# Two attention stages: mask rows inside the stacks of the second, single q and k products with swapped copies in the first

## The edit

In the masked attention, the rows 72 to 124 of the stacks, which no part used, now hold the mask for the first 128 queries: row by row the distinct mask patterns over the keys in the k stack, and for each query a 1 in the row of its pattern in the q stack. The maxima move to rows 125 to 127, and the score product by query now spans 128 rows. The identity-and-mask product stays for the second tile of queries and keys alone. The two first stacks are filled with copies of a table in place of memsets; the third is filled by two DMAs from the first, and from the third sequence on a further DMA per sequence sets the three maxima rows of the q stack to zero, for which TensorE waits. In the rotated attention, q and k are one product each, and the halves of the partitions are swapped while they are evacuated, in three instructions in place of one.

```diff
 
+def mask_rows(mask):
+
+    first, last = 9 * HD, P - 3
+    q_rows, k_rows = np.zeros((P, SEQ), np.float32), np.ones((P, SEQ), np.float32)
+    k_rows[first:last] = 0
+    kinds, kind = np.unique(mask[:P], axis=0, return_inverse=True)
+    assert len(kinds) <= last - first
+    k_rows[first:first + len(kinds)] = kinds
+    q_rows[first + kind.reshape(-1), np.arange(P)] = 1
+    return q_rows, k_rows
+
+
...
     MASKED = not rope
+    MAXROW, SQ_ROWS = (P - PARTS, P) if MASKED else (96, 96)
...
     if MASKED:
-        first_key = [int(np.flatnonzero(~allowed[i * P:(i + 1) * P].all(0))[0]) for i in range(KT)]
-        end_query = [int(np.flatnonzero(~allowed[:, i * P:(i + 1) * P].all(1))[-1]) + 1 for i in range(KT)]
+        first_key = int(np.flatnonzero(~allowed[P:2 * P].all(0))[0])
+        end_query = int(np.flatnonzero(~allowed[:, P:2 * P].all(1))[-1]) + 1
...
         k = sems(nc, own, "lp xn xtp xt stats power qp qe kp ke vp ve rot full p0 p1 rest p2 put0 put1 got0 got1 got2 zero vz bias sq mx ms0 ms1 "
-                          "mtp0 mtp1 mc0 mc1 maxed0 maxed1 clear st ex pv oc to rs nm tu tc out xa", f"{name}_")
-        put, got = (k["put0"], k["put1"]), (k["got0"], k["got1"], k["got2"])
+                          "mtp0 mtp1 mc0 mc1 maxed0 maxed1 clear st ex pv oc to rs nm tu tc out xa wipe0 wipe1 wipe2 zr", f"{name}_")
+        put, got, wiped = (k["put0"], k["put1"]), (k["got0"], k["got1"], k["got2"]), (k["wipe0"], k["wipe1"], k["wipe2"])
+        zero_rows = nc.dram_tensor(f"{name}_zero_rows", (PARTS, HEADS * SEQ), BF16, kind="Internal").ap() if MASKED else None
...
 
-        def pe_project(pe, b, ws, done):
-            for n, wt in enumerate(ws):
-                ins = nc.tensor.matmul(misc[:, n * SEQ:(n + 1) * SEQ], wt[:], m.xt[:, b, PAD:], start=(n == 0), stop=True,
-                                       skip_group_check=True)
-            ins.then_inc(done, 1)
-
         def pe_q(pe, b):
-            pe_project(pe, b, (a.wq1, a.wq2) if rope else (a.wq1,), k["qp"])
+            nc.tensor.matmul(misc[:, 0:SEQ], a.wq1[:], m.xt[:, b, PAD:], start=True, stop=True).then_inc(k["qp"], 1)
...
             pe.wait_ge(k["qe"], b + 1)
-            pe_project(pe, b, (a.wk1, a.wk2) if rope else (a.wk1,), k["kp"])
+            nc.tensor.matmul(misc[:, 0:SEQ], a.wk1[:], m.xt[:, b, PAD:], start=True, stop=True).then_inc(k["kp"], 1)
...
                 pe.wait_ge(got[r], GOT * (b // STACKS + 1))
+                if MASKED and b >= 2:
+                    pe.wait_ge(wiped[r], 16 * (b // STACKS + 3 if r == 2 else b // STACKS))
...
                 bank = ps[:, slot(unit) + c, :].rearrange("p (g t) -> p g t", g=2)
-                if MASKED:
-                    lo, hi = first_key[i], key_end[i]
+                by_product = MASKED and i == 1
+                if by_product:
+                    lo, hi = first_key, key_end[i]
...
                     h = GS * j + 2 * c + g
-                    ins = nc.tensor.matmul(bank[:, g, 0:key_end[i]], q_stack[0:MAXROW, r, h, i * P:(i + 1) * P],
-                                           k_stack[0:MAXROW, r, h, 0:key_end[i]], start=(g == 0 and not MASKED), stop=True,
+                    ins = nc.tensor.matmul(bank[:, g, 0:key_end[i]], q_stack[0:SQ_ROWS, r, h, i * P:(i + 1) * P],
+                                           k_stack[0:SQ_ROWS, r, h, 0:key_end[i]], start=(g == 0 and not by_product), stop=True,
...
                 bank = ps[:, slot(unit) + c, :].rearrange("p (g t) -> p g t", g=2)
-                if MASKED:
-                    hi = end_query[i]
-                    nc.tensor.matmul(bank[:, :, lo:hi], m.identb[:], a.mask_k[:, i:i + 1, lo:hi].to_broadcast([P, 2, hi - lo]),
+                by_product = MASKED and i == 1
+                if by_product:
+                    hi = end_query
+                    nc.tensor.matmul(bank[:, :, P:hi], m.identb[:], a.mask_k[:, i:i + 1, P:hi].to_broadcast([P, 2, hi - P]),
...
                     ins = nc.tensor.matmul(bank[:, g, lo:], k_stack[:, r, h, i * P:(i + 1) * P], q_stack[:, r, h, lo:],
-                                           start=(g == 0 and not MASKED), stop=True, skip_group_check=True)
+                                           start=(g == 0 and not by_product), stop=True, skip_group_check=True)
...
             sp.wait_ge(put[b % 2], PUT * (b // 2 + 1))
-            if b < STACKS:
+            if b < (STACKS - 1 if MASKED else STACKS):
                 sp.wait_ge(k["clear"], 2 * (r + 1))
+            elif b < STACKS:
+                sp.wait_ge(k["clear"], 2)
...
                          k_dram[b % 2].rearrange("a c d h t -> (a c d) (h t)")).then_inc(got[r], 16)
+            if MASKED and b >= 2:
+                sp.dma_start(q_stack[MAXROW:P, r, :, :].rearrange("p h t -> p (h t)"), zero_rows).then_inc(wiped[r], 16)
+
+        def sp_mask_rows(sp, r):
+            sp.dma_start(q_stack[STACK:MAXROW, r, :, :].rearrange("p h t -> p (h t)"),
+                         q_stack[STACK:MAXROW, 0, :, :].rearrange("p h t -> p (h t)")).then_inc(wiped[r], 16)
+            sp.dma_start(k_stack[STACK:P, r, :, :].rearrange("p h t -> p (h t)"),
+                         k_stack[STACK:P, 0, :, :].rearrange("p h t -> p (h t)")).then_inc(wiped[r], 16)
...
                 if rope:
-                    nc.vector.tensor_tensor(raw[:, b, n, :], misc, a.turns, ALU.mult).then_inc(evacuated, 1)
+                    nc.vector.tensor_tensor(raw[:, b, n, 0:SEQ], misc[:, 0:SEQ], a.turns[:, 0:SEQ], ALU.mult)
+                    nc.vector.tensor_tensor(raw[0:P // 2, b, n, SEQ:], misc[P // 2:P, 0:SEQ], a.turns[0:P // 2, SEQ:], ALU.mult)
+                    nc.vector.tensor_tensor(raw[P // 2:P, b, n, SEQ:], misc[0:P // 2, 0:SEQ], a.turns[P // 2:P, SEQ:],
+                                            ALU.mult).then_inc(evacuated, 1)
...
             if r < STACKS - 1 and i % 4 < 2:
-                ins = nc.vector.memset(q_stack[:, r, half, :].bitcast(F32), 0.0)
+                ins = nc.vector.tensor_copy(q_stack[:, r, half, :], a.mask_q[:, 0:1, :].to_broadcast([P, HALF, SEQ]))
...
             elif r < STACKS - 1:
-                ins = nc.vector.memset(k_stack[:, r, half, :].bitcast(F32), PAIR_OF_ONES)
+                ins = nc.vector.tensor_copy(k_stack[:, r, half, :], a.mask_k[:, 0:1, :].to_broadcast([P, HALF, SEQ]))
...
         def sp_first(sp):
+            if MASKED:
+                sp.wait_ge(k["clear"], 1)
+                sp.dma_start(zero_rows, q_stack[MAXROW:P, 0, :, :].rearrange("p h t -> p (h t)")).then_inc(k["zr"], 16)
+                sp.wait_ge(k["zr"], 16)
...
                 gets(1)
+                if MASKED:
+                    sp_mask_rows(sp, 2)
...
                             act.wait_ge(k["p0"], b - 1)
-                        nc.scalar.activation(raw[:, b % 2, n, :], misc, ACT.Copy).then_inc(evacuated, 1)
+                        nc.scalar.activation(raw[:, b % 2, n, 0:SEQ], misc[:, 0:SEQ], ACT.Copy)
+                        nc.scalar.activation(raw[0:P // 2, b % 2, n, SEQ:], misc[P // 2:P, 0:SEQ], ACT.Copy)
+                        nc.scalar.activation(raw[P // 2:P, b % 2, n, SEQ:], misc[0:P // 2, 0:SEQ], ACT.Copy)\
+                            .then_inc(evacuated, 1)
...
                     pool_parts(pool, 1)
-                    if MASKED:
-                        clear_stack(STACKS - 1)
...
     mask = np.where(allowed_pairs(), 0, NEG).astype(np.float32)
+    q_rows, k_rows = mask_rows(mask)
     same = np.arange(P) % PG
     d.update({
-        "a1_wq1": wq[straight].T, "a1_wq2": wq[crossed].T, "a1_wk1": wk[straight].T, "a1_wk2": wk[crossed].T,
+        "a1_wq1": wq[straight].T, "a1_wk1": wk[straight].T,
...
         "head_rows": (np.arange(P)[:, None] // MHD == np.arange(MH)[None, :]).astype(np.float32),
-        "mask_q": mask.reshape(2, P, SEQ).transpose(1, 0, 2),
-        "mask_k": mask.T.reshape(2, P, SEQ).transpose(1, 0, 2),
+        "mask_q": np.stack([q_rows, mask[P:]], axis=1),
+        "mask_k": np.stack([k_rows, mask.T[P:]], axis=1),
...
```

More of the change, by code:

```diff
@@ L93 @@
     "tables": "mask_q mask_k m_mask",
-    "late": "gate lora_b wi wi_b wo a1_wq1 a1_wq2 a1_wk1 a1_wk2 a1_wv a1_wo a1_turns a2_wq a2_wk a2_wv a2_wo a2_bq "
+    "late": "gate lora_b wi wi_b wo a1_wq1 a1_wk1 a1_wv a1_wo a1_turns a2_wq a2_wk a2_wv a2_wo a2_bq "
             "head_rows m_q m_k m_v m_o m_bqkv m_gb m_gate sort_before",
@@ L146, in load_weights @@
     a1, a2 = w.a1, w.a2 = Net(), Net()
-    a1.wq1, a1.wq2, a1.wk1, a1.wk2, a1.wv, a1.wo = (late(f"a1_{n}", DIM) for n in "wq1 wq2 wk1 wk2 wv wo".split())
+    a1.wq1, a1.wk1, a1.wv, a1.wo = (late(f"a1_{n}", DIM) for n in "wq1 wk1 wv wo".split())
     a1.turns = late("a1_turns", 2 * SEQ)
@@ L1171, in attention @@
     STACK = PARTS * PARTS * HD
-    MAXROW = 96
     PAIR_OF_ONES = (127 * 128 * 65537 - 127 * 2 ** 23) / 2.0 ** 23 + 1.0
@@ L2627, in lay_out @@
     straight = (np.r_[0:HD:2, 1:HD:2][:, None] + HD * np.arange(HEADS)).reshape(-1)
```

(1 more changed line is left out.)

## What the kernel has to compute

```python
# first attention, per head
x1, x2 = x[..., 0::2], x[..., 1::2]
q = concat(x1 * cos - x2 * sin, x1 * sin + x2 * cos)      # the same for k
attn = softmax(q @ k.T / sqrt(8)); out = attn @ v
...
# second attention, per head
chunk = pos // 100
allowed = (chunk[None, :] <= chunk[:, None]) | (pos[None, :] <= pos[:, None] + 50)
scores = where(allowed, q @ k.T, finfo.min)
```

## Baseline

| What | Value |
|---|---|
| median of three runs | 1174.3 us (1172.8 to 1179.13) |
| the profiled execution's own time | 1178.28 us |
| its span | 1177.0 us |
| TensorE (PE) busy | 902.4 us, 77% |
| VectorE (DVE) busy | 790.0 us, 67% |
| ScalarE (ACT) busy | 519.4 us, 44% |
| GpSimd (POOL) busy | 521.1 us, 44% |
| score products of the first attention start | 445.6 us |
| last score product by query of the second | 972.0 us |

### One profiled run, no edit

One profiled execution on the slowest core, in us unless ns is written; L12 is line 12 of the kernel. 1 busy time (PEld: TensorE's weight loads), 2 busy tenths in 40 slices (PEclk: granted clock), 3 DMA queues, 4 the chain that ended last, 5 costly groups with the idle time before them and its releaser, 6 DMA issues. The chain is left out here.

```text
span 1177.0 us, 17881 instructions
## 1 busy us (share of the span) xinstructions
PE 902.4 (77%) x6006; PEld 556.7 (47%) x6006; DVE 790.0 (67%) x1652; ACT 519.4 (44%) x1014; POOL 521.1 (44%) x411
## 2 busy tenths in 40 slices
PE   3798888687883885888887948954888988884993
PEld 1233343333562363555544638832555664463981
DVE  6799999997246458777747766456766654775335
ACT  2777767441322311555566732220344445772220
POOL 2598989894033525454002036753221201112672
PEclk9898989798997897899998988975799998997997
DMA  6532413203700014434203011213524310001122
GB/s 232 189 119 72 134 56 123 68 1 95 191 2 1 1 50 112 123 83 107 73 2 143 2 39 42 53 46 94 136 69 122 84 43 2 1 1 45 44 47 79
DMA packets 69952, 86.02 MB, mean 73 GB/s; under 512 B 5696, under 2 KB 57896, under 8 KB 67176
## 3 DMA queue, kind: packets, MB, share of 16 engines
q1 hardware_dynamic: 66920, 78.84, 23.2%
q0 software_dynamic: 2944, 6.04, 1.9%
HBM read 65.30 MB, written 19.14 MB: 72 GB/s over the span
## 5 line engine op out<-in xcount | busy, mean ns | idle before, releaser
L1600 DVE TENSOR_REDUCE at_max<-psum 128x4 f32<-128x1024 f32 (+1 forms) x128 | 147.6, 1163 | 85.6 <-PE psum L1278 85.4
L1692 ACT ACTIVATE at_e<-psum 128x1024 f32<-128x1024 f32 (+1 forms) x128 | 122.8, 960 | 102.7 <-PE psum L1305 102.1
L456 POOL TENSOR_TENSOR h_state<-h_state,c_rows 128x1024 f32<-128x1024 f32 x64 | 151.5, 2383 | 19.3 <-DVE h_state L539 17.7
L539 DVE TENSOR_TENSOR_SCAN h_state<-psum,h_state 128x1024 f32<-128x1024 f32 x64 | 144.4, 2282 | 1.9 <-ACT psum L734 0.4
L288 POOL TENSOR_TENSOR ln_rstd<-ln_var_eps,minus_half 128x4 f32<-128x4 f32 x37 | 39.5, 1068 | 219.4 <-DVE ln_var_eps L281 219.4
L598 PE MATMUL psum<-h_state,ident 128*128 128x512 f32 x256 | 125.5, 621 | 1.6 <-POOL h_state L456 1.5
L734 ACT ACTIVATE psum<-delta,pack_early 128x510 f32<-128x510 f32 x128 | 82.4, 679 | 55.7 <-DVE h_state L539 55.5
L1305 PE MATMUL psum<-at_q_stack,at_k_stack 128*128 128x256 bf16 (+1 forms) x512 | 81.1, 271 | 7.5 <-DVE at_max L1600 7.3
L1278 PE MATMUL psum<-at_k_stack,at_q_stack 96*128 96x256 bf16 (+1 forms) x512 | 84.9, 282 | 1.3 <-DMA at_k_stack<-at_k_parts 1.3
L2336 ACT ACTIVATE ex_h_t<-psum 128x512 f32<-128x512 f32 x46 | 27.5, 598 | 126.3 <-PE psum L2249 126.3
L1319 PE MATMUL psum<-at_e,at_v 128*32 128x256 f32 (+1 forms) x1024 | 78.7, 381 | 0.5 <-ACT at_v L1707 0.3
(11 more groups left out here) (328 smaller groups left out, 2134.5 us busy)
## 6 DMA issues: line engine op xcount, KB each, us to landing
c_rows<-bc_rows_scratch SPq DMA_DIRECT2D x32, 512.0 KB, 4.0
at_k_parts<-at_qk_parts SPq DMA_DIRECT2D x48, 192.0 KB, 6.4
at_q_stack<-at_q_parts SPq DMA_DIRECT2D x48, 192.0 KB
at_k_stack<-at_k_parts SPq DMA_DIRECT2D x16, 576.0 KB
toeplitz<-kernel_scratch SPq DMA_DIRECT2D x8, 1024.0 KB, 11.2
b_rows<-bc_rows_scratch SPq DMA_DIRECT2D x20, 256.0 KB, 5.2
e_w<-in_m_w_dram SPq DMA_DIRECT2D x2, 2048.0 KB, 10.3
at_q_parts<-at_qk_parts SPq DMA_DIRECT2D x16, 192.0 KB, 3.9
```

The costliest lines, as they stand in the source:

```text
L456: nc.gpsimd.tensor_tensor(h, h, cs[:, n:n + 1, :].to_broadcast([P, CH, BANK]), ALU.mult)\
L539: nc.vector.tensor_tensor_scan(h, decay_banks(unit).rearrange("p c t -> p (c t)"), h, 0.0, ALU.mult, ALU.add).then_inc(s["ss_h"], 1)
L1600: nc.vector.tensor_reduce(mx[:, i, GS * j:GS * j + GS], slot_heads(("sq", s, i))[:, :, 0:key_end[i]], AX.X, ALU.max).then_inc(k["mx"], 1)
L1692: nc.scalar.activation(e[:, s % 2, i, :, lo:], slot_heads(unit)[:, :, lo:], ACT.Exp, scale=SCALE).then_inc(k["ex"], 1)
```

## Forecast, written ahead of the run

The prediction took TensorE to set the pace in both attentions. It summed 8.5 (second attention) + 2 (first) - 1 (start of the second) = 9.5 us off 1174.3, giving 1165 us, range 1157 to 1173.

## Timing with the edit

Run time went up by 1.3%.

The kernel became slower: 1191.12 us median of 4 runs (1187.54 to 1192.78) against 1176.72 us before in runs beside it. The ratio is 1.0128, 95% interval 1.0093 to 1.0164, so about 15 us. The span is 1191.5 us; TensorE is busy 897.0 us of it (before 902.4), VectorE 790.9, ScalarE 525.2, GpSimd 519.8. TensorE has a little less to do and the kernel takes longer: the loss is waiting and a lower granted clock.

A forecast was written before the change was run, and what follows sets the result against it.

The forecast's parts named there:

- the 900 KB copy of mask rows into the third stack is hidden: Masked (second) attention: copying mask rows into the third stack should be hidden; no time was counted for it.
- The small transfers of zero rows: Masked attention: extra zero-row transfers and waits on them come about four steps ahead of use and should be hidden.
- the masked attention gains 8 to 9 us: Second attention: 908 fewer columns a step save TensorE 0.41 us, 13 us over 32 steps; two thirds counted.
- the first attention gains 2 us of the 7 that its products took: First attention: sixteen products of about 0.46 us go, 7 us of TensorE; longer evacuations leave 2 us gained.
- ScalarE's longer evacuation: First attention: one evacuation of 0.60 us becomes three of about 0.38, 0.55 us longer, twelve times, delaying TensorE and exponentials.
- VectorE's copies in place of memsets cost nothing: Expert stage: VectorE's copies replacing memsets lie in slack, so no time was counted for them.
- the start of the masked attention costs 1 us: Start of the second attention: more transfers and a wait ahead of the first store cost 1 us.
- The strongest way to the other side: Both attentions: evacuations cost 8 us over 16 calls, slot latency leaves 3 us gained, time 1179; chance of slower 0.09.

## Looking back

### Why the prediction was wrong

The forecast was a gain of some 9 us; the kernel lost about 15.

The main cause of the slowdown is one transfer: the copy of 53 mask rows into the third stack of the masked attention. It ran on one of the 16 DMA engines (mean share 0.07, 23 GB/s at its end), the transfers of the first sequence's maxima stood behind it, and TensorE waited 13.5 us. With that copy alone issued as 48 and 5 rows the whole change ran at 0.9981 of the time before (1173.5 against 1175.1 us) instead of 1.0128 (1191.1 against 1176.7 us).

Point by point:

- **That the 900 KB copy of mask rows into the third stack is hidden** was the step that failed: the sum put it at nothing. It was judged by its bytes alone; its own consumer, the third sequence, does come much later. I didn't ask over how many engines it spreads, nor what small, urgent transfer is issued behind it: the maxima, 4 KB each, issued 5 us later and needed at once. The pause was 13.5 us; a second wait of 2.6 us and the low clock behind the pause brought the cost to some 17 us. The small transfers of zero rows, one a sequence, were hidden as forecast: no wait of TensorE on them stands in the traces. By the Trainium skill, "DMA: Bandwidth & Descriptors", section "Why a DMA increments its semaphore by 16 and not by 1", 53 rows go to one engine and 48 rows to 16; the run in two pieces agrees, its pause is gone.
- **That the masked attention gains 8 to 9 us** from 908 columns less a step was right as a mechanism. The mask product's 0.09 us came off each bank: a unit of two banks by query fell from 0.53 to 0.35 us. A sequence at full clock takes 19.94 us instead of 20.99 while projections run, and 17.79 instead of 19.01 after them, so 1.05 and 1.22 us each where the forecast came to 1.1. In all, with the copy in two pieces, the stretch from the first to the last transpose of maxima fell from 146.1 to 139.6 us, 6.5 us. Two other kernels with the masked attention unchanged took 143.2 and 147.3 us over the same stretch, so the gain is 3.6 to 7.7 us, and the term was over-sized by 1 to 5 us.
- **That the first attention gains 2 us of the 7 that its products took** had the wrong sign. This part alone was slower, ratio 1.0035 (1.0007 to 1.0063), 4 us by the ratio and 2.4 by the medians. The 0.46 us taken for a product was the mean of one record, and a product has two; but at full clock a product held TensorE for 0.43 us (from 0.97 us for two to 0.54 for one, start to start), so the 7 us came out all the same. That ScalarE's longer evacuation (three instructions, 1.14 us instead of 0.60) eats into the gain was right. That it leaves a part over was not: the evacuation's end is what GpSimd's chain starts from, VectorE's small operations wait for GpSimd's, and TensorE's next slot waits for VectorE. At full clock the period stayed at 19.87 us against 19.89. And the pause of TensorE grew from 1.48 to 2.04 us; behind 8 of 9 such pauses the granted clock fell, to 0.63 to 0.72 over 5 us, against 2 of 9 behind the shorter ones. The forecast had no term for the clock. With one evacuating instruction the same single products gave 0.9945 and periods of 19.02 and 19.18 us.
- **That VectorE's copies in place of memsets cost nothing** holds for the instructions: 0.70 and 0.77 us instead of 0.91. The expert stage nevertheless took 1.4 us longer, from 56.2 to 57.6 us. With the copies it took 57.6 to 58.3 us in three kernels, with the memsets 56.2 to 56.9 in three; the last expert stage, which nothing changed, varied just as much, from 56.9 to 58.2 us, so that the copies cause it isn't shown.
- **That the start of the masked attention costs 1 us** didn't show: from the last tile of the expert stage to the first score product it took 51.4 us against 51.6.
- **The strongest way to the other side** that I named, longer evacuations and slots bound by latency, to 1179 us, touched the smaller cause only. The large one wasn't among my rivals.

The two parts add up: 10 us for the masked attention's alone (1.0089) and 4 us for the first attention's (1.0035), against 15 for both. With the copy in two pieces the whole change only broke even (0.9981, 0.9957 to 1.0005): what the masked attention gains, the first attention and the expert stage take.

### What to carry to other kernels

For a new transfer ask not only when its own reader needs it but how its rows divide over the DMA engines, and which small transfer with a waiting reader is issued behind it; 53 rows in one piece cost 17 us more than in pieces of 48 and 5, behind which no pause was left. When a saved product is paid for with more instructions on the engine that evacuates it, follow the evacuation's end: what starts from it (here GpSimd, then VectorE, then the slot) takes the gain back, and a pause of TensorE that grows by half a microsecond can cost granted clock on top: here sequences that took 19.9 us at full clock took 20.9 to 22.5 with the fall.

### What the runs showed of the hardware

- An SBUF-to-SBUF copy of 53 partitions moved at 23 to 27 GB/s with one DMA engine's share (0.06 to 0.07 of 16); while it ran, transfers of 4 KB issued 5 us behind it kept TensorE waiting 13.5 us, and the issue of three further stores took 10.74 us instead of 1.60.
- ScalarE's evacuation from PSUM takes 0.38 us for 64 partitions x 256 and for 128 x 256 alike; splitting by partitions saves nothing.
- VectorE's operations on 16 elements with two SBUF inputs take 0.17 us, and 1.14 to 1.19 us while GpSimd works, ending with its operation. The Trainium skill, "SBUF — State Buffer", section "SBUF: two separate sides", has the rule for it: the two engines share a port pair that one of them holds for a whole instruction. These rows agree.
- TensorE's clock went from the upper level, 1.00, down to a mean of 0.66 over 5 us, so at the lower level for most of it, behind a pause of 2.03 us. In six kernels, three sequences each, it fell behind 8 of 9 pauses of 2.03 or 2.04 us and behind 2 of 9 of 1.47 or 1.48 us.
